# One weight part of the neighbour one-hot is multiplied on GpSimd instead of VectorE

## The chip, the cores and the metric

The kernel runs on one core of one Trainium2 chip. The core has TensorE (matmuls), VectorE, ScalarE, GpSimd and SyncE (which here only issues DMAs); they run their own instruction streams and meet at semaphores. The metric is the device time of one execution in microseconds (us); less is better. In the rows PE is TensorE, PEld its weight loads, DVE is VectorE, ACT is ScalarE and POOL is GpSimd.

## What is computed

Four graph layers run over 3125 nodes with 128 features, with a residual addition and a layer norm after each. There are 103125 edges, sorted by target. The change lies in the second layer, in the sum over the neighbours with edge weights:

```python
msg = feat[edge_src] * edge_weight[:, None]
neigh_sum = jax.ops.segment_sum(msg, edge_dst, num_segments=n)
deg = jax.ops.segment_sum(jnp.ones_like(edge_weight), edge_dst, num_segments=n)
h_neigh = neigh_sum / jnp.maximum(deg, 1.0)[:, None]
h_neigh = h_neigh @ W_neigh.T
rst = feat @ W_self.T + b_self + h_neigh
```

## The kernel before

All is done with dense matmuls. The nodes are 25 tiles (`NT`) of 128. For the neighbour layer the kernel builds a weighted adjacency matrix tile by tile and multiplies the node features with it. A column of this matrix is one target node. The sources of its edges stand in lists of up to 64 slots; two nodes share a column of 128 partitions, so there are 13 pairs (`PAIRS`) of tiles with 128 columns each, the last one shorter. A source's number is split into a low part (0 to 127) and a high part (tile 0 to 24). `wlists` has five lists: the low part, the high part, and the edge weight as three bfloat16 numbers whose sum is the float32 weight.

The unit of work is a **batch** of 8 columns (`CB`), 200 in all (`NBAT`), built by `neigh_batch` in two buffers `b`:

- `high_hot` (L692, VectorE): 8 x 25 = 200 columns of bfloat16, 1 where the high part fits. It writes part 0 of `hot_high` and signals `high_ready`.
- `low_hot` (L687, VectorE): for 6 of the 8 columns 128 values each, 768 columns, into `hot_low`. The other two are made by ScalarE (`low_hots`, L1093 and L1097), which signals `low_ready`.
- the multiplication (L865, VectorE): part 0 times each of the three weight parts gives parts 1 to 3 of `hot_high`, 600 columns. It signals `hot_ready`.

All three VectorE instructions read two operands in SBUF and write to SBUF. VectorE waits for `hot_used` before it fills a buffer again, so it is at most two batches ahead of TensorE.

A **group** is two batches, 16 columns. TensorE's `group` (L1369) waits for `hot_ready` and `low_ready` of each batch and does 48 small matmuls for it (8 columns x 2 nodes x 3 parts), then signals `hot_used`. ScalarE copies the result out of PSUM (L1076) into `AW`. Between two groups TensorE multiplies the features of some node tiles with the columns of the pair before (`neigh`, L1401, float32), and at a pair's end come the copy L1136, the product with the weights L1415 and VectorE's `take` (L753, L795, L798). In the first pair, TensorE does the layer's product with `W_self` in these gaps instead.

The order on each engine is the order of the code, with hardware loops (`Fori`) over two batches on VectorE and over two pairs on TensorE. GpSimd's stream has 25 gathers early in the program (L511), then the wait for the last layer's table, then 808 gathers (L503). In the neighbour layer it has nothing to do. SyncE's queue carries nothing of the batches.

Of the kernel before, what the change touches and what calls it, by code (L numbers as in the profile page):

```python
# [21 lines left out]
ALU = mybir.AluOpType  # L22
# [3 lines left out]
P = 128  # L26
N = 3125
NT = -(-N // P)
# [14 lines left out]
CB = 8  # L43
# [4 lines left out]
NBAT = NGRP * CG // CB  # L48
# [53 lines left out]
def quick_program(nc, a, out, verdict, sems):  # L102
    with ExitStack() as ctx:
        def sb(name, shape, dt=F32):
            return ctx.enter_context(nc.sbuf_tensor("quick_" + name, shape, dt))

        def sem(name):
            return sems.enter_context(nc.semaphore("quick_" + name))
# [15 lines left out]
        hot_high = sb("hot_high", [P, 2, 4, CB * NT], BF16)  # L124
# [50 lines left out]
        wlists = T3[:, :, :, :].rearrange("p a b c -> p (a b c)")[:, 0:5 * COLS].rearrange("p (k m) -> p k m", k=5)  # L175
# [64 lines left out]
        squared = sem("squared")  # L240
        low_ready = sem("low_ready")
        high_ready = sem("high_ready")
        hot_ready = sem("hot_ready")
        hot_used = sem("hot_used")
        grp_free = sem("grp_free")
# [235 lines left out]
        def wide(ap, n):  # L481

            return ap.unsqueeze(2).broadcast_to([ap.shape[0], ap.shape[1], n])
# [14 lines left out]
        @block.gpsimd  # L498
        def _(pool):
            def gather(r, out_of, table, arrived):  # L500
                pool.sem_inc(scr, 1)
                for t in range(U):
                    pool.indirect_dma_start(out=out_of(r, t), out_offset=None, in_=table[:, :],  # L503
                                            in_offset=bass.IndirectOffsetOnAxis(ap=idx[:, r, t:t + 1], axis=0)
                                            ).then_inc(arrived[r], 16)


            pool.wait_ge(rows_ready, 1)
            pool.wait_ge(table_in, 8 * 16)
            for j in range(NT):  # L510
                pool.indirect_dma_start(out=RAW[:, j, :], out_offset=None, in_=rows_d[:, :],  # L511
                                        in_offset=bass.IndirectOffsetOnAxis(ap=row_i[:, 1, j:j + 1], axis=0)
                                        ).then_inc(lists_in, 16)

            pool.wait_ge(xw_out, 16 * item_count["last"])

            def rows_of(r, k):

                pool.wait_ge(gathered_used, k)
                pool.wait_ge(idx_ready, k)  # L520
                gather(r, lambda r, t: G[:, r, t, :], table_d, rows_got)

            with pool.Fori(0, NU // 3) as i:
                for r in range(3):
                    rows_of(r, i * 3 + (r + 1))
            rows_of(0, NU - 1)
            rows_of(1, NU)
# [3 lines left out]
        def _(v):  # L531
# [8 lines left out]
            tt, ts = v.tensor_tensor, v.tensor_scalar  # L540
# [150 lines left out]
            def high_hot(b, m, lists):  # L691
                return tt(hot_high[:, b, 0, :].rearrange("p (c j) -> p c j", c=CB),  # L692
                          iota_b[:, 0:NT].unsqueeze(1).broadcast_to([P, CB, NT]),
                          wide(lists[:, 1, bass.ds(m, CB)], NT), ALU.is_equal)
# [165 lines left out]
            def neigh_batch(b, at, m):  # L860
                v.wait_ge(hot_used, at + 1)
                high_hot(b, m, wlists).then_inc(high_ready, 1)
                low_hot(b, m, wlists, CB - CA_WEIGHT)
                v.wait_ge(high_ready, at + 1)
                tt(hot_high[:, b, 1:4, :].rearrange("p k (c j) -> p k c j", c=CB),  # L865
                   hot_high[:, b, 0:1, :].rearrange("p k (c j) -> p k c j", c=CB).broadcast_to([P, 3, CB, NT]),
                   wlists[:, 2:5, bass.ds(m, CB)].unsqueeze(3).broadcast_to([P, 3, CB, NT]),
                   ALU.mult).then_inc(hot_ready, 1)

            k_self = first_item["self"]  # L870
# [339 lines left out]
        def _(pe):  # L1210
# [135 lines left out]
            for m in range(10):  # L1346
                k, half = m // 2, m % 2
# [10 lines left out]
            def group(g, b0, first, parts):  # L1358

                pe.wait_ge(grp_free, first)  # L1360
                for b in range(2):
                    pe.wait_ge(hot_ready, b0 + b)
                    pe.wait_ge(low_ready, b0 + b + 1)
                    for c in range(CB):
                        at = (b * CB + c) * NT
                        for h in range(2):
                            sl = slice(h * SLOTS, (h + 1) * SLOTS)
                            for n_p, part in enumerate(parts):
                                ins = mm(ps[:, 4 + 2 * g + h, at:at + NT], hot_low[sl, b, c * P:(c + 1) * P],  # L1369
                                         hot_high[sl, b, part, c * NT:(c + 1) * NT],  # L1370
                                         start=(n_p == 0), stop=(n_p == len(parts) - 1))
                    ins.then_inc(hot_used, 1)
# [705 lines left out]
def build(nc, a, out):  # L2078

    with ExitStack() as sems:  # L2080
        verdict = sems.enter_context(nc.sbuf_tensor("verdict", [1, 1], I32))
        quick_program(nc, a, out, verdict, sems)
        general_program(nc, a, out, verdict, sems)
# [23 lines left out]
```

## Time and profile before

| | us |
|---|---|
| median of three runs | 3050.4 |
| lowest and highest | 3049.07, 3056.45 |
| the profiled execution | 3049.74 |
| its span | 3047.4 |

Over the span TensorE's matmuls are busy 2420.3 us (79%), VectorE 1380.2 (45%), ScalarE 654.4 (21%), GpSimd 807.6 (27%). These shares are means over stages that differ: the adjacency matrix and the first layer until about 730 us, the neighbour layer until 1206, five layers with the plain adjacency matrix until 1967, and the last layer with its gathers until the end. What a change in one stage is worth is read in that stage.

The mean granted clock of TensorE is 0.76 of full speed. In a stretch, 1.00 is 2.4 GHz and 0.50 is 1.2 GHz.

### The profile page before, as it was taken

To read this page: it belongs to the slowest core of one execution; us is meant where nothing else is said; L and a number is where in the kernel's file an instruction comes from. 1 tells how busy PE (TensorE), PEld (TensorE's weight loads), DVE (VectorE), ACT (ScalarE), POOL (GpSimd) and SP (SyncE) were. 2 spreads that over 40 slices of the span, in tenths; PEclk is the share of its full clock that TensorE was granted. 3 is DMA by queue.
4 is the path that set the end of the run, shared out by engine and by line. 5 is a ranking of instruction groups with operands and counts; after the bars stand their busy time and mean duration, and the time that the engine had idled before them with its cause. 6 is when DMAs were issued, how large, how long until landed. Compare 5 with 4: busy or idle time off the path is not lost.

```text
span 3047.4 us, 61400 instructions
## 1 busy us (share of the span) xinstructions
PE 2420.3 (79%) x23968; PEld 1816.1 (60%) x23968; DVE 1380.2 (45%) x2793; ACT 654.4 (21%) x1485; POOL 807.6 (27%) x837
## 2 busy tenths in 40 slices
PE   6848889986988887999999999767765656677774
PEld 4636654444777776964555554467665556666764
DVE  8488864688789997960000010222222222222224
ACT  0124448201577774001110120100000000000000
POOL 0300000000000000000000000077777777777773
PEclk8555569998689998999999999855568786555555
DMA  3300000256000000200000000122222222222221
GB/s 90 44 28 0 0 14 1 79 177 109 3 4 4 4 3 7 58 28 1 1 1 1 1 1 1 30 59 57 59 58 58 58 57 58 59 58 58 59 58 43
DMA packets 98832, 113.21 MB, mean 37 GB/s; under 512 B 35812, under 2 KB 70153, under 8 KB 98395
## 3 DMA queue, kind: packets, MB, share of 16 engines
q0 software_dynamic: 27056, 56.28, 7.2%
q1 hardware_dynamic: 71598, 54.25, 6.7%
q8 instruction: 149, 2.44, 0.4%
q14 instruction: 29, 0.24, 0.0%
HBM read 104.84 MB, written 7.27 MB: 37 GB/s over the span
## 4 chain that ended last, share of the span: by engine, by line
PE 43%; POOL 23%; issue 16%; DVE 13%; DMA 2%; DVEq 1%; ACT 0%; POOLq 0%; SPq 0%; ACTq 0%
POOL quick_big L503 23%; PE quick_ps L1331 22%; PE quick_ps L1464 4%; PE quick_ps L1282 3%; PE quick_ps L1380 3%; DVE quick_hot_high L865 3%; PE quick_ps L1369 3%; PE quick_ps L1401 2%; PE quick_ps L1289 2%; DVE quick_hot_high L708 1%; PE quick_ps L1284 1%; DMA quick_big<-quick_low 1%; DVE quick_big L578 1%; DVE quick_hot_high L692 1%; PE quick_ps L1246 1%
## 5 line engine op out<-in xcount | busy, mean ns | idle before, releaser
L503 POOL DMA_INDIRECT quick_big<-quick_table,quick_idx x808 | 783.5, 970 | 2070.6 <-DVE quick_idx L958 1824.5
L1502 PE MATMUL quick_ps<-quick_big 128*128 128x128 f32 x1616 | 383.3, 411 | 324.2 <-DVE quick_big L970 288.4
L1502 PEld LDWEIGHTS quick_ps<-quick_big 128*128 128x128 f32 x1616 | 327.2, 301 | 378.4 <-DVE quick_big L970 314.8
L1331 PE MATMUL quick_ps<-quick_A,quick_T 128*128 128x512 fp8e4 (+1 forms) x2625 | 533.5, 359 | 15.4 <-DVE quick_T L737 15.4
L1331 PEld LDWEIGHTS quick_ps<-quick_A,quick_T 128*128 128x128 bf16 x2625 | 224.8, 99 | 266.2 <-issue 34.2
L1508 PEld LDWEIGHTS quick_ps<-quick_big 128*128 128x128 f32 x1616 | 335.2, 315 | 0.0
L1508 PE MATMUL quick_ps<-quick_big 128*128 128x76 f32 x1616 | 333.5, 395 | 0.0
L966 DVE COPY quick_idx<-quick_src_e 128x8 int32 (+1 forms) x98 | 16.9, 172 | 578.9 <-DMA quick_big<-quick_table,quick_idx 578.9
L970 DVE TENSOR_TENSOR quick_big<-quick_big,quick_ps 128x512 f32<-128x512 f32 x202 | 138.9, 688 | 230.6 <-PE quick_ps L1502 212.1
L1199 ACT COPY quick_big<-quick_ps 128x128 f32<-128x128 f32 x101 | 26.9, 266 | 1005.1 <-PE quick_ps L1496 1005.1
L578 DVE TENSOR_TENSOR quick_big<-quick_const,quick_rel_e 128x608 f32<-128x608 f32 (+1 forms) x303 | 231.0, 788 | 2.7 <-PE quick_ps L1246 1.4
L1369 PE MATMUL quick_ps<-quick_hot_high,quick_hot_low 64*128 64x25 bf16 x9600 | 154.9, 173 | 90.2 <-DVE quick_hot_high L865 73.3
L1380 PE MATMUL quick_ps<-quick_hot_high,quick_hot_low 128*128 128x50 bf16 x1600 | 185.2, 275 | 36.0 <-DVE quick_hot_high L708 28.2
L1331 PE MATMUL quick_ps<-quick_A,quick_big 128*128 128x512 fp8e4 (+1 forms) x1050 | 205.5, 357 | 0.0
L1369 PEld LDWEIGHTS quick_ps<-quick_hot_high,quick_hot_low 64*128 64x128 bf16 x9600 | 137.2, 95 | 112.9 <-issue 86.3
L1380 PEld LDWEIGHTS quick_ps<-quick_hot_high,quick_hot_low 128*128 128x128 bf16 x1600 | 149.5, 149 | 71.8 <-issue 67.2
L687 DVE TENSOR_TENSOR quick_hot_low<-quick_iota_b,quick_T 128x768 bf16<-128x768 bf16 x200 | 189.9, 950 | 0.1
L1401 PE MATMUL quick_ps<-quick_big,quick_T 128*128 128x128 f32 x1250 | 182.9, 306 | 0.0
L1010 ACT COPY quick_PTc<-quick_ps 128x512 f32<-128x512 f32 (+1 forms) x70 | 38.0, 542 | 659.9 <-PE quick_ps L1331 648.5
L1401 PEld LDWEIGHTS quick_ps<-quick_big,quick_T 128*128 128x128 f32 x1250 | 166.4, 214 | 7.4 <-issue 5.3
L1093 ACT ACTIVATE quick_T<-quick_iota_b,quick_T 128x128 bf16<-128x128 bf16 x400 | 139.0, 395 | 122.8 <-PE quick_ps L1369 112.3
L1331 PEld LDWEIGHTS quick_ps<-quick_A,quick_big 128*128 128x128 bf16 x1050 | 92.3, 99 | 108.8 <-issue 6.8
(197 smaller groups left out, 2415.0 us busy)
## 6 DMA issues: line engine op xcount, KB each, us to landing
quick_big<-quick_low SPq DMA_DIRECT2D x101, 256.0 KB, 3.8
quick_big<-quick_table,quick_idx POOLq DMA_INDIRECT x808, 2.5
quick_big<-in_edge_attr_dram SPq DMA_DIRECT2D x200, 64.0 KB, 1.8
quick_wlist<-quick_big SPq DMA_DIRECT2D x1, 2080.0 KB, 6.8
quick_T<-quick_wlist SPq DMA_DIRECT2D x1, 2080.0 KB, 16.4
quick_table<-quick_T SPq DMA_DIRECT2D x6, 256.0 KB, 2.2
out_dram<-quick_X SPq DMA_DIRECT2D x1, 1536.0 KB
quick_big<-in_dst_dram SPq DMA_DIRECT2D x2, 402.5 KB
```

Source lines behind the costliest of these rows:

```text
L503: pool.indirect_dma_start(out=out_of(r, t), out_offset=None, in_=table[:, :], in_offset=bass.IndirectOffsetOnAxis(ap=idx[:, r, t:t + 1], a ...
L578: return tt(to, iota[:, 0:WIN].unsqueeze(1).broadcast_to([P, U, WIN]), wide(rel_e[:, bass.ds(u * U, U)], WIN), ALU.is_equal)
L687: return tt(hot_low[:, b, 0:n_c * P].rearrange("p (c l) -> p c l", c=n_c), iota_b[:, :].unsqueeze(1).broadcast_to([P, n_c, P]), wide(lists ...
L970: tt(sl, sl, ps[:, 7, :].rearrange("p (t f) -> p t f", t=4), ALU.mult).then_inc(msg_ready, 1)
L1093: ins = act.activation(squares[:, c * P:(c + 1) * P], iota_b[:, :], ACT.Square, bias=minus_low[:, bass.ds(m * ca + c, 1)])
L1331: ins = mm(p_bank(k)[:, 0:wide_n], parts[:, j, part, :], A8[:, j, c * P:c * P + wide_n], start=(j == 0 and part == 0), stop=(j == NT - 1 a ...
L1369: ins = mm(ps[:, 4 + 2 * g + h, at:at + NT], hot_low[sl, b, c * P:(c + 1) * P], hot_high[sl, b, part, c * NT:(c + 1) * NT], start=(n_p == ...
L1380: ins = mm(ps[:, 4 + r, c * 2 * NT:(c + 1) * 2 * NT], low[:, c, :], high[:, c, :], start=True, stop=True)
L1401: ins = mm(p_bank(k0 + par)[:, i * P:(i + 1) * P], T[:, j, :], AW[:, 2 * par + i, j, :], start=False, stop=False, skip_group_check=True)
L1464: ins = mm(ps[0:EK + 1, b, bass.ds(col, WIN)], eas[:, r, t, :], hot_d[:, r, t, :], start=False, stop=False, skip_group_check=True)
L1502: ins = mm(ps[:, 7, t * P:(t + 1) * P], ea_t[:, r, :], EWB[:, 4 * h + t, :], start=True, stop=True)
L1508: ins = mm(ps[:, b, bass.ds(col, WIN)], G[:, r, t, :], hot_d[:, r, t, :], start=False, stop=False, skip_group_check=True)
```

## The change

The third weight part is taken out of VectorE's multiplication, which has parts 1 and 2 left (400 columns instead of 600). GpSimd multiplies part 0 with the third weight list into part 3, 200 columns per batch, in a loop of its own over the 200 batches, ahead of its wait for the last layer's table. It starts a batch when `high_ready` has counted it and signals `third_ready`; TensorE waits for that too.

```diff
+        third_ready = sem("third_ready")
...
+            def third_part(b, m, k):
+                pool.wait_ge(high_ready, k)
+                pool.tensor_tensor(hot_high[:, b, 3, :].rearrange("p (c j) -> p c j", c=CB),
+                                   hot_high[:, b, 0, :].rearrange("p (c j) -> p c j", c=CB),
+                                   wide(wlists[:, 4, bass.ds(m, CB)], NT), ALU.mult).then_inc(third_ready, 1)
+
+            with pool.Fori(0, NBAT // 2) as i:
+                for b in range(2):
+                    third_part(b, (i * 2 + b) * CB, i * 2 + (b + 1))
...
-                tt(hot_high[:, b, 1:4, :].rearrange("p k (c j) -> p k c j", c=CB),
-                   hot_high[:, b, 0:1, :].rearrange("p k (c j) -> p k c j", c=CB).broadcast_to([P, 3, CB, NT]),
-                   wlists[:, 2:5, bass.ds(m, CB)].unsqueeze(3).broadcast_to([P, 3, CB, NT]),
+                tt(hot_high[:, b, 1:3, :].rearrange("p k (c j) -> p k c j", c=CB),
+                   hot_high[:, b, 0:1, :].rearrange("p k (c j) -> p k c j", c=CB).broadcast_to([P, 2, CB, NT]),
+                   wlists[:, 2:4, bass.ds(m, CB)].unsqueeze(3).broadcast_to([P, 2, CB, NT]),
                    ALU.mult).then_inc(hot_ready, 1)
...
                     pe.wait_ge(hot_ready, b0 + b)
+                    pe.wait_ge(third_ready, b0 + b)
                     pe.wait_ge(low_ready, b0 + b + 1)
```

The lines behind the addition have higher numbers in the changed kernel: L692 becomes L703, L687 L698, L865 L876, L1369 L1381, and L503 L504. The GpSimd multiplication is L518.

VectorE in the first two batches of the neighbour layer before, with the last instruction of the layer norm ahead of them (each row is the instruction's number, line, operation, what it writes and reads, and its shape):

```order
424 L811 TENSOR_SCALAR quick_T<-quick_X,quick_mv,quick_sd 128x128 x25
425 L692 TENSOR_TENSOR quick_hot_high<-quick_iota_b,quick_T 128x200
426 L687 TENSOR_TENSOR quick_hot_low<-quick_iota_b,quick_T 128x768
427 L865 TENSOR_TENSOR quick_hot_high<-quick_hot_high,quick_T 128x600
428 L692 TENSOR_TENSOR quick_hot_high<-quick_iota_b,quick_T 128x200
```

And in the changed kernel at the same place:

```order
424 L822 TENSOR_SCALAR quick_T<-quick_X,quick_mv,quick_sd 128x128 x25
425 L703 TENSOR_TENSOR quick_hot_high<-quick_iota_b,quick_T 128x200
426 L698 TENSOR_TENSOR quick_hot_low<-quick_iota_b,quick_T 128x768
427 L876 TENSOR_TENSOR quick_hot_high<-quick_hot_high,quick_T 128x400
428 L703 TENSOR_TENSOR quick_hot_high<-quick_iota_b,quick_T 128x200
```

The order stays; only the third instruction of a batch is shorter.

GpSimd before, between the early gathers and the loop of the last layer (`ISA` and `REGISTER_ALU` are waits and index arithmetic):

```order
6 L511 DMA quick_A<-quick_rows,quick_row_i 128x256 x25
7 L523 UNCONDITIONAL_BRANCH
8 L523 ISA
9 L503 DMA quick_big<-quick_table,quick_idx 128x128 x8
10 L519 REGISTER_ALU
```

And in the changed kernel, where a loop over two batches stands between them:

```order
6 L512 DMA quick_A<-quick_rows,quick_row_i 128x256 x25
7 L522 UNCONDITIONAL_BRANCH
8 L522 ISA
9 L518 ISA x2
10 L518 TENSOR_TENSOR quick_hot_high<-quick_hot_high,quick_T 128x200
11 L517 REGISTER_ALU
12 L518 ISA
13 L518 TENSOR_TENSOR quick_hot_high<-quick_hot_high,quick_T 128x200
14 L522 REGISTER_ALU
15 L522 COMPARE_AND_BRANCH
```

The loop runs 100 times; the gathers of the last layer come behind it.

## Rows read from the trace of the kernel before

**Rows 1.** Busy time by stretch: PE, PEld, DVE, ACT, POOL, clock, DMA, GB/s
```profile
748.00:1206.00 458.00, 381.31 (x11035) 340.53 (x11036) 391.71 (x678) 320.84 (x819) 0.00 (x0) 0.84 0.01 3
748.00:804.00 56.00, 53.02 (x893) 40.81 (x893) 33.36 (x53) 29.38 (x75) 0.00 (x0) 0.50 0.01 2
804.00:1168.00 364.00, 294.54 (x9385) 268.08 (x9386) 333.51 (x574) 272.72 (x698) 0.00 (x0) 0.89 0.02 4
```

**Rows 2.** Timeline within a pair: start, duration, engine, line, operation [idle before]
```profile
849.91 0.36 DVE L692 TENSOR_TENSOR quick_hot_high<-quick_iota_b,quick_T 128x200 bf16<-128x200 bf16 x1
...
850.12 0.78 PE L1369 MATMUL quick_ps<-quick_hot_high,quick_hot_low 64*128 64x25 bf16 x48 [0.78 <-DVE quick_hot_high L865]
850.19 0.95 DVE L687 TENSOR_TENSOR quick_hot_low<-quick_iota_b,quick_T 128x768 bf16<-128x768 bf16 x1
...
850.83 1.60 PE L1401 MATMUL quick_ps<-quick_big,quick_T 128*128 128x128 f32 x12
851.05 0.78 DVE L865 TENSOR_TENSOR quick_hot_high<-quick_hot_high,quick_T 128x600 bf16<-128x600 bf16 x1
851.06 0.69 ACT L1093 ACTIVATE quick_T<-quick_iota_b,quick_T 128x128 bf16<-128x128 bf16 x2 [0.28 <-PE quick_ps L1369]
851.75 0.36 DVE L692 TENSOR_TENSOR quick_hot_high<-quick_iota_b,quick_T 128x200 bf16<-128x200 bf16 x1
851.78 0.51 ACT L1097 ACTIVATE quick_hot_low<-quick_T,quick_const 128x256 bf16<-128x256 bf16 x1
...
852.20 0.86 ACT L1076 COPY quick_big<-quick_ps 128x400 f32<-128x400 f32 x2
...
853.80 0.78 PE L1369 MATMUL quick_ps<-quick_hot_high,quick_hot_low 64*128 64x25 bf16 x48 [0.66 <-DVE quick_hot_high L865]
...
854.51 2.05 PE L1401 MATMUL quick_ps<-quick_big,quick_T 128*128 128x128 f32 x16
...
855.43 0.36 DVE L692 TENSOR_TENSOR quick_hot_high<-quick_iota_b,quick_T 128x200 bf16<-128x200 bf16 x1
```

**Rows 3.** Waits from 810 to 1140 us: total, times, longest
```profile
PE quick_ps L1369 <- DVE quick_hot_high L865: 47.2, 69, 2.1
DVE quick_hot_high L692 <- PE quick_ps L1369: 24.7, 16, 2.5
...
ACT quick_T L1093 <- ACT quick_hot_low L1097: 8.6, 43, 0.2
```

**Rows 4.** Timeline behind the border between two pairs
```profile
873.73 1.47 PE L1369 MATMUL quick_ps<-quick_hot_high,quick_hot_low 64*128 64x25 bf16 x96 [3.42 <-issue]
...
875.66 3.76 PE L1401 MATMUL quick_ps<-quick_big,quick_T 128*128 128x128 f32 x16
```

**Rows 5.** All instructions of L865: shortest, median, longest in ns
```profile
L865 DVE TENSOR_TENSOR quick_hot_high<-quick_hot_high,quick_T x200: 771/774/778, 748.4 to 1196.6; 128x600 bf16<-128x600 bf16 x100
```

**Rows 6.** Groups of VectorE, 810 to 1140 us: busy, mean ns, idle before
```profile
L687 DVE TENSOR_TENSOR quick_hot_low<-quick_iota_b,quick_T 128x768 bf16<-128x768 bf16 x157 | 149.1, 950 | 0.1
...
L865 DVE TENSOR_TENSOR quick_hot_high<-quick_hot_high,quick_T 128x600 bf16<-128x600 bf16 x157 | 121.6, 774 | 0.0
...
L692 DVE TENSOR_TENSOR quick_hot_high<-quick_iota_b,quick_T 128x200 bf16<-128x200 bf16 x157 | 56.5, 360 | 27.2 <-PE quick_ps L1369 24.7
```

**Rows 7.** Groups of GpSimd over the whole span
```profile
L503 POOL DMA_INDIRECT quick_big<-quick_table,quick_idx x808 | 783.5, 970 | 2070.6 <-DVE quick_idx L958 1824.5 <-issue 245.4 <-PE quick_ps L1508 0.6
...
L2098 POOL MEMSET const-uint8-127<- 128x1 uint8 x1 | 0.1, 121 | 0.0
...
L2098 POOL MEMSET const-float32-0.0<- 128x1 f32 x1 | 0.1, 101 | 0.2 <-issue 0.2
```

**Rows 8.** Timeline of the last layer: GpSimd and VectorE at once
```profile
2506.64 0.95 POOL L503 DMA_INDIRECT quick_big<-quick_table,quick_idx  x1 [0.31 <-issue]
2506.68 0.79 DVE L578 TENSOR_TENSOR quick_big<-quick_const,quick_rel_e 128x608 f32<-128x608 f32 x1
```

**Rows 9.** Timeline: GpSimd's first gather of the last layer
```profile
1971.78 1.39 POOL L503 DMA_INDIRECT quick_big<-quick_table,quick_idx  x1 [1824.54 <-DVE quick_idx L958]
```

## The prediction

> **What bounds the kernel now.** I read the busy time by stretch first. The neighbour layer takes 748 to 1206 us, 458 of the span's 3047.4 us, and GpSimd does nothing in it [rows 1]. Its first 56 us belong to TensorE: it is busy 53.02 of 56 us at a granted clock of 0.50 (1.2 GHz), while VectorE is busy 33.36 us. From 804 to 1168 us it is the other way round: VectorE is busy 333.51 of 364 us (92%), TensorE 294.54 (81%), ScalarE 272.72 (75%) [rows 1]. The change touches nothing outside these 458 us, so the rest of the program is counted at its present time.
>
> The timeline shows one group of 16 columns, which is two batches [rows 2]. For each batch VectorE runs three instructions back to back: the high one-hot (L692, 0.36 us), six columns of the low one-hot (L687, 0.95), and the multiplication by three weight parts (L865, 0.78). It starts the next batch 1.84 us after the last (849.91, 851.75, and two batches later 855.43), so a group costs 3.68 us. TensorE idles 0.78 and 0.66 us for L865 in the two groups that these rows touch. The waits say the same of the long stretch from 810 to 1140 us: TensorE lost 47.2 us to L865, VectorE lost 24.7 us to TensorE [rows 3]. The latter is lost near the borders between column pairs: TensorE is idle for 3.42 us there, starts 96 matmuls at once at 873.73, and then its 16 float32 matmuls of L1401 take 3.76 us at the lower clock, against 2.05 us in the middle of a pair [rows 2, 4].
>
> So **VectorE's batch sets the pace from 804 us on**: 200 batches in all [rows 5], 16 of them in the first pair, where TensorE hides everything, which leaves 184 on the path.
>
> **The change part by part.** *The shorter multiplication.* L692 has 200 columns in 0.360 us, L687 768 columns in 0.950, so a column costs 0.590 / 568 = 1.04 ns, and the 600 of L865 should take 0.950 − 168 × 0.00104 = 0.775; the row says 0.774 [rows 6]. With 400 columns it takes 0.774 − 0.208 = 0.57 us. If nothing else changed, the batch would take 1.63 us: −0.21 us.
>
> *The GpSimd instruction.* One of 128x200 per batch. The trace has no such GpSimd instruction. Its cheapest rows are memsets of one column at 0.10 to 0.12 us; its others are the gathers of L503 at 0.97 us, with 0.30 us of issue between them [rows 7, 8]. The lower bound is 0.11 us and 200 columns at VectorE's rate of 1.04 ns, together 0.32 us; the upper bound is the gather's 0.97. Neither row is near, so I take the middle, 0.65 us. As an instruction beside VectorE's it would be hidden: it may start when L692 ends, and L687 and the shorter L865 still take 0.86 + 0.57 = 1.4 us, which covers even 0.97 and a wake-up of 0.1 to 0.3 us. If GpSimd took more than 1.4 us per batch, it would itself be what TensorE waits for.
>
> *What it takes from VectorE.* This decides the case. Both engines would now read the same tiles (the high one-hot and the weight lists) at the same time, and no row shows such a stretch. The price lies between nothing and the whole duration of the GpSimd instruction. The nearest rows speak for nothing: the gather at 2506.64 takes 0.95 us with VectorE's L578 running through it, and L578 takes 0.79, where the rate above gives 608 columns 0.783 [rows 8]. But a gather only makes descriptors; it streams no 128-partition operand, so it is a weak witness. I take the **whole** duration: the two take turns. Then the back-to-back start is also lost where GpSimd comes in between. VectorE now starts an instruction 0.09 us before the last one's end (L687 starts at 850.19 and lasts 0.95, L865 starts at 851.05) [rows 2]. Per batch: −0.21 + 0.65 + 0.09 = +0.53 us, so 2.37 us instead of 1.84.
>
> The Trainium skill speaks against this change here. Its page "SBUF — State Buffer", section "Who interferes with whom", says that VectorE and GpSimd share one pair of SBUF ports as an exclusive lock held for a whole instruction, and that a VectorE instruction with two SBUF inputs contends with a GpSimd instruction that reads SBUF; all three instructions of a batch are of that kind. By it the turn-taking is certain, and without it the batch would be 1.63 us. The page "GPSIMD Engine Reference", section 3.1, gives 4497 ns for a two-input float32 operation of 2048 columns on GpSimd, an estimate of 0.44 us for 200 columns, 0.55 us with the memset's 0.11. By that the sum below would be 3110 us. No run here shows either yet.
>
> *The third semaphore.* TensorE waits for third_ready ahead of low_ready in each batch. What is queued behind that wait is the batch's 48 matmuls, the other batch, and L1401; VectorE's and ScalarE's next instructions wait for those matmuls through hot_used. One more wait that is already met costs nothing that a row can price, since TensorE idles at this place anyway [rows 2]. GpSimd's loop stands before its wait for the table; the first gather starts at 1971.78 us, long after, and is not delayed [rows 9].
>
> *What swallows a part.* VectorE's idle time of 24.7 us for 157 batches is 24.7 × 184 / 157 = 29 us on the path [rows 3, 6]. A slower VectorE arrives later at TensorE's late groups and waits less. I count two thirds, −19 us; all of it, −29, goes with the dear end.
>
> **Sum.** 184 × 0.53 = +98, less 19, is +78 us. The profiled execution took 3049.7 us (span 3047.4 and 2.3 around it), 0.7 below the median of 3050.4, so I add to it: **3128 us**. With 0.32 us for GpSimd: 184 × 0.20 − 19 = +18, 3068 us. With 0.97: 184 × 0.85 − 29 = +127, 3177 us.
>
> **The rivals.**
> *No turns: faster.* If the two engines run freely beside each other, VectorE's group falls to 3.26 us, and another engine becomes the bound. ScalarE's round in a group is L1093 to L1097 twice, 0.72 + 0.51 each, plus L1076 at 0.86, plus 0.20 us of its own wait: about 3.5 us. TensorE's is 0.78 + 0.78 and 2.05 or 1.60 for L1401, 3.2 to 3.6 [rows 2, 3]. So a group falls from 3.68 to about 3.46, and 92 groups give −20 us: 3030 us. For it: the gather beside L578, and that GpSimd is idle. Against it: both read large tiles of the same memory. Faster than before holds as long as GpSimd takes under 0.2 us a batch from VectorE. Chance 0.20.
> *Turns by element.* If VectorE is only slowed for a half of GpSimd's time, a batch changes by −0.21 + 0.33 = +0.12, 184 × 0.12 − 19 = +3 us: 3053 us. Chance 0.13, about 0.09 of it within the band of no change.
> *TensorE's clock falls too.* A group of 4.74 us leaves TensorE busy for 3.4 of it (72%), with gaps near 1 us. It fell to 1.2 GHz so far after a gap of 3.42 us, not after those of 0.7 to 0.9 [rows 2, 4]. At 1.2 GHz its group is 1.47 for 96 matmuls and 3.76 for 16 of L1401 (14 on average: 3.3), with 0.3 of issue about 5.1 us, more than VectorE's 4.74: 92 × 0.35 = +32 on the forecast, 3160 us. Chance 0.15.
> *The change does not do what it says* would be a GpSimd instruction so late that VectorE, two batches ahead, always stops for it: a group would be 2 × 1.63 for VectorE, 0.65 for GpSimd and 0.78 for TensorE's first batch with some 0.2 of signals, 4.9 us, close to the forecast's 4.74; it belongs to the forecast's own spread.
>
> **How the numbers follow.** The forecast has 0.52 (3068 to 3177 us), turns by element 0.13, the clock 0.15, no turns 0.20. The band of no change is 0.3%, 9 us, which is about what a measurement of this kernel can tell. Faster: 0.20. Same: 0.09. Slower: 0.52 + 0.15 + 0.04 = 0.71. The range must leave out at most 0.2: from 3030 (half of the faster case below it) to 3185 us (a little above the dear end, with most of the clock case).
>
> **What would show it.** In the profile after, L876 (the multiplication) should have 400 columns and 0.57 us where it runs alone. If the engines take turns, VectorE's instructions become longer or start later just where a GpSimd instruction runs, starts of L703 lie some 2.4 us apart, and the stage ends near 1284 instead of 1206 us. If they don't, L703's starts lie 1.63 to 1.75 us apart, and ScalarE and TensorE lose their idle time. If it is the clock, the granted clock of the long stretch falls from 0.89 towards 0.5. The stages before 748 us and the ones behind the neighbour layer keep their lengths. The forecast fails if GpSimd's instruction is outside 0.32 to 0.97 us, or if the first use of it costs a start-up on the path.

## The result: 0.8% slower, and the profile after

The changed kernel takes 3073.9 us (median of 4 runs, 3066.8 to 3078.2), the kernel before 3049.7 us in the same comparison. The ratio is 1.0077 with an interval of [1.0063, 1.0091]: slower by some 24 us, where 78 were forecast. The profiled execution has a span of 3073.4 us, 26.0 more than before.

The busy time of the first pair and of the long stretch behind it, in the changed kernel, in the columns of [rows 1]:

```profile
748.00:804.00 56.00, 50.08 (x805) 38.52 (x806) 35.34 (x54) 28.18 (x70) 16.33 (x16) 0.50 0.01 3
804.00:1168.00 364.00, 288.45 (x8829) 262.42 (x8824) 328.28 (x536) 256.12 (x654) 163.72 (x160) 0.83 0.01 3
```

In the same 364 us GpSimd is now busy for 163.72, VectorE still for 90%, and TensorE gets fewer instructions done (8829 for 9385) at a granted clock of 0.83 instead of 0.89. The first pair takes 57.6 us from its first batch to the second pair's, instead of 57.1.

The timeline within a pair of the changed kernel answers to [rows 2]; only VectorE and GpSimd are shown:

```profile
854.42 0.35 DVE L703 TENSOR_TENSOR quick_hot_high<-quick_iota_b,quick_T 128x200 bf16<-128x200 bf16 x1
...
854.70 0.94 DVE L698 TENSOR_TENSOR quick_hot_low<-quick_iota_b,quick_T 128x768 bf16<-128x768 bf16 x1
855.04 0.98 POOL L518 TENSOR_TENSOR quick_hot_high<-quick_hot_high,quick_T 128x200 bf16<-128x200 bf16 x1 [0.97 <-DVE quick_hot_high L703]
...
855.57 0.88 DVE L876 TENSOR_TENSOR quick_hot_high<-quick_hot_high,quick_T 128x400 bf16<-128x400 bf16 x1
...
856.38 0.35 DVE L703 TENSOR_TENSOR quick_hot_high<-quick_iota_b,quick_T 128x200 bf16<-128x200 bf16 x1
```

A batch starts every 1.96 us (854.42, 856.38), where it was 1.84. The three ends are to be read together. The low one-hot L698 ends at 855.64, as long as ever. The GpSimd instruction ends 0.38 us later, at 856.02. The multiplication L876 starts to be counted at 855.57 and ends at 856.45, 0.43 us after GpSimd; its 400 columns at 1.04 ns are 0.42 us. So it streams only when GpSimd is through.

The groups of the changed kernel from 810 to 1140 us, which answer to [rows 6], and the waits, which answer to [rows 3]:

```profile
L518 POOL TENSOR_TENSOR quick_hot_high<-quick_hot_high,quick_T 128x200 bf16<-128x200 bf16 x147 | 150.5, 1024 | 180.3 <-DVE quick_hot_high L703 180.3
...
L698 DVE TENSOR_TENSOR quick_hot_low<-quick_iota_b,quick_T 128x768 bf16<-128x768 bf16 x147 | 139.1, 946 | 0.1
...
L876 DVE TENSOR_TENSOR quick_hot_high<-quick_hot_high,quick_T 128x400 bf16<-128x400 bf16 x147 | 130.3, 887 | 0.0
```

```profile
PE quick_ps L1381 <- DVE quick_hot_high L876: 60.1, 59, 4.6
DVE quick_hot_high L703 <- PE quick_ps L1381: 28.8, 21, 2.2
```

The multiplication has a third fewer columns and takes longer than before: 0.887 us for 0.774. At the rate of the prediction it would be 0.57 without GpSimd; the surplus is 0.32 us. TensorE waits more for VectorE than in [rows 3] (60.1 for 47.2 us), and VectorE does not wait less for TensorE (28.8 for 24.7 us, in fewer batches).

### The profile page after: what moved, and what is told of

Its sections match the earlier page's. It is cut to its first block, busy times and chain, and to the rows that moved or that the text cites. A ratio compares the mean times of both kernels' runs of the same rounds, so it can differ in the third digit from the quotient of the medians.

```text
span 3073.4 us, 62510 instructions
## 1 busy us (share of the span) xinstructions
PE 2443.1 (79%) x23968; PEld 1834.7 (60%) x23968; DVE 1401.8 (46%) x2793; ACT 654.6 (21%) x1485; POOL 1009.9 (33%) x1037
## 4 chain that ended last, share of the span: by engine, by line
PE 45%; POOL 22%; issue 16%; DVE 13%; DMA 2%; DVEq 1%; ACT 0%; POOLq 0%; SPq 0%
POOL quick_big L504 22%; PE quick_ps L1342 22%; PE quick_ps L1476 4%; PE quick_ps L1293 3%; DVE quick_hot_high L876 3%; PE quick_ps L1392 3%; PE quick_ps L1413 3%; PE quick_ps L1381 3%; PE quick_ps L1300 2%; PE quick_ps L1295 1%; PE quick_ps L1257 1%; DVE quick_hot_high L719 1%; DMA quick_big<-quick_low 1%; DVE quick_hot_high L703 1%; DVE quick_big L589 1%
## 5 line engine op out<-in xcount | busy, mean ns | idle before, releaser
L504 POOL DMA_INDIRECT quick_big<-quick_table,quick_idx x808 | 781.3, 967 | 1020.6 <-DVE quick_idx L969 774.7
L518 POOL TENSOR_TENSOR quick_hot_high<-quick_hot_high,quick_T 128x200 bf16<-128x200 bf16 x200 | 204.6, 1023 | 873.1 <-DVE quick_hot_high L703 873.1
L1381 PE MATMUL quick_ps<-quick_hot_high,quick_hot_low 64*128 64x25 bf16 x9600 | 154.9, 174 | 102.5 <-DVE quick_hot_high L876 93.8
L1381 PEld LDWEIGHTS quick_ps<-quick_hot_high,quick_hot_low 64*128 64x128 bf16 x9600 | 137.9, 95 | 125.7 <-issue 104.6
L1413 PE MATMUL quick_ps<-quick_big,quick_T 128*128 128x128 f32 x1250 | 194.0, 318 | 0.0
L698 DVE TENSOR_TENSOR quick_hot_low<-quick_iota_b,quick_T 128x768 bf16<-128x768 bf16 x200 | 189.3, 946 | 0.1
L1413 PEld LDWEIGHTS quick_ps<-quick_big,quick_T 128*128 128x128 f32 x1250 | 176.8, 226 | 7.6 <-issue 5.5
L876 DVE TENSOR_TENSOR quick_hot_high<-quick_hot_high,quick_T 128x400 bf16<-128x400 bf16 x200 | 177.3, 887 | 0.0
```

Source lines behind the costliest of these rows:

```text
L518: pool.tensor_tensor(hot_high[:, b, 3, :].rearrange("p (c j) -> p c j", c=CB), hot_high[:, b, 0, :].rearrange("p (c j) -> p c j", c=CB), w ...
L698: return tt(hot_low[:, b, 0:n_c * P].rearrange("p (c l) -> p c l", c=n_c), iota_b[:, :].unsqueeze(1).broadcast_to([P, n_c, P]), wide(lists ...
L876: tt(hot_high[:, b, 1:3, :].rearrange("p k (c j) -> p k c j", c=CB), hot_high[:, b, 0:1, :].rearrange("p k (c j) -> p k c j", c=CB).broadc ...
L1413: ins = mm(p_bank(k0 + par)[:, i * P:(i + 1) * P], T[:, j, :], AW[:, 2 * par + i, j, :], start=False, stop=False, skip_group_check=True)
```

## The experiments

The theory is **turns**: GpSimd's reading of SBUF and a VectorE instruction with two operands in SBUF exclude each other, and the one that comes second waits. Against it stand: the 400-column form is slow by itself; the shared tile is the reason; any GpSimd instruction disturbs; GpSimd slows VectorE evenly while it runs. All times are medians, and so are the differences in us; the ratio with its interval is against the kernel before on the same chip.

### Gain without the price

```diff
-                tt(hot_high[:, b, 1:4, :].rearrange("p k (c j) -> p k c j", c=CB),
+                tt(hot_high[:, b, 1:3, :].rearrange("p k (c j) -> p k c j", c=CB),
...
-                    group(g % 2, q * (P // CB) + (2 * g + 1), q * (P // CG) + (g + 1), (1, 2, 3))
+                    group(g % 2, q * (P // CB) + (2 * g + 1), q * (P // CG) + (g + 1), (1, 2, 1))
```

VectorE's multiplication is that of the change, and GpSimd has no loop. The kernel leaves out the third weight part: TensorE takes the first part a second time in its place, so that its 48 matmuls per batch stay.

> Leaves out the third weight part: VectorE multiplies two parts (400 columns), GpSimd does nothing, and TensorE takes the first part a second time in place of the third, so its 48 matmuls per batch stay. This is the change's gain without GpSimd's work. Theory turns (GpSimd and VectorE take turns at SBUF; GpSimd holds VectorE up by 0.32 us per batch): the multiplication takes 0.57 us as against 0.885 in the changed kernel, VectorE's batch 1.63 us, ScalarE and TensorE become the bound at about 3.46 us per group: -20 us against before, between -10 and -38. Rival (the 400-column form itself is slow, 0.885 us, whatever GpSimd does): the batch takes 1.96 us and the time is about +24 us.

3031.9 us, ratio 0.994 [0.9915, 0.9964]. The group of the multiplication in this kernel:

```profile
L865 DVE TENSOR_TENSOR quick_hot_high<-quick_hot_high,quick_T 128x400 bf16<-128x400 bf16 x165 | 93.4, 566 | 0.0
```

The form alone takes 0.566 us, as worked out. The gain of the shorter multiplication is there, 20 us, and VectorE waits more for TensorE (42.2 us from 810 to 1140 us instead of 24.7). GpSimd's part of the changed kernel therefore costs some 44 us: 24 of loss and 20 of gain not had.

### The price alone

The kernel before with a GpSimd multiplication beside it that shares no tile that VectorE writes:

```diff
+            def third_part(b, m, k):
+                pool.wait_ge(high_ready, k)
+                pool.wait_ge(third_ready, k)
+                pool.tensor_tensor(spare[:, :].rearrange("p (c j) -> p c j", c=CB),
+                                   wlists[:, 2, 0:CB * NT].rearrange("p (c j) -> p c j", c=CB),
+                                   wide(wlists[:, 4, bass.ds(m, CB)], NT), ALU.mult).then_inc(third_ready, 1)
...
+                    pe.wait_ge(third_ready, b0 + b + 1)
```

> The kernel before, whole, with all three parts on VectorE, and besides a GpSimd multiplication of 200 columns per batch that reads only the constant weight lists and writes a spare tile nobody reads. TensorE waits for it as in the changed kernel. This is the price of GpSimd's instruction by itself, with no tile shared with VectorE's writes. Turns: L865 grows from 0.774 to about 1.09 us, the batch from 1.84 to 2.16, 184 x 0.32 = +59 us. Rival (VectorE is only held up because both touch the one-hot tile): L865 stays 0.774 us and the time within 5 us of before.

3109.7 us, ratio 1.0199 [1.0165, 1.0233], 57 us slower; 59 were expected.

```profile
L880 DVE TENSOR_TENSOR quick_hot_high<-quick_hot_high,quick_T 128x600 bf16<-128x600 bf16 x134 | 146.8, 1095 | 0.0
L521 POOL TENSOR_TENSOR quick_offs<-quick_T 128x200 bf16<-128x200 bf16 x134 | 137.6, 1027 | 194.4 <-DVE quick_hot_high L707 194.4
```

The 600-column multiplication takes 1.095 us instead of 0.774: the same 0.32 us. Neither engine touches a tile that the other writes, so the shared one-hot tile isn't the reason.

### A GpSimd instruction that only writes

The kernel is the one of the last experiment but for this:

```diff
-                pool.tensor_tensor(spare[:, :].rearrange("p (c j) -> p c j", c=CB),
-                                   wlists[:, 2, 0:CB * NT].rearrange("p (c j) -> p c j", c=CB),
-                                   wide(wlists[:, 4, bass.ds(m, CB)], NT), ALU.mult).then_inc(third_ready, 1)
+                pool.sem_inc(scr, 1)
+                pool.memset(spare[:, :], 0.0).then_inc(third_ready, 1)
```

> As e2, but GpSimd's instruction is a memset of the same 200 columns of the spare tile: it writes SBUF and reads nothing. Turns at the read side only (as the Trainium skill, page SBUF - State Buffer, section Who interferes with whom, says): L865 stays 0.774 us, the time within 5 us of before. Rival (any GpSimd instruction on SBUF holds VectorE up): L865 grows by the memset's length, 0.2 to 0.3 us, +35 to +55 us.

3056.4 us, ratio 1.0013 [0.9999, 1.0027].

```profile
L879 DVE TENSOR_TENSOR quick_hot_high<-quick_hot_high,quick_T 128x600 bf16<-128x600 bf16 x154 | 119.3, 774 | 0.0
```

VectorE's multiplication keeps its 0.774 us with a memset of the same 200 columns in every batch (0.27 us each). But the memset starts inside the low one-hot and is over before the multiplication starts, so the rows to look at are these:

```profile
853.16 0.95 DVE L701 TENSOR_TENSOR quick_hot_low<-quick_iota_b,quick_T 128x768 bf16<-128x768 bf16 x1
853.42 0.27 POOL L522 MEMSET quick_offs<- 128x200 bf16 x1 [1.57 <-DVE quick_hot_high L706]
854.03 0.78 DVE L879 TENSOR_TENSOR quick_hot_high<-quick_hot_high,quick_T 128x600 bf16<-128x600 bf16 x1
```

The memset runs from 853.42 to 853.69 while the low one-hot, with two operands in SBUF, streams until 854.11: neither waits, and the low one-hot's mean is 0.950 us as before. GpSimd's writes cost VectorE's instructions nothing here. The Trainium skill, page "SBUF — State Buffer", section "Who interferes with whom", says that a VectorE instruction with two SBUF inputs contends with a GpSimd instruction that reads SBUF and not with one that only writes it; these rows agree.

The median is 4 us above that of the kernel before, with a ratio of 1 just inside the interval. The profiled execution shows where they lie: the layer itself is 7 us longer, though no VectorE instruction is. More on this below.

### One operand of the one-hots in PSUM

```diff
+        iota_ps = psb[:, 3, 0:P]
...
+            if items[k][0] == "neigh":
+                return ps[:, 2, slot[k] * 256:slot[k] * 256 + 256]
...
-                high_hot(b, m, wlists).then_inc(high_ready, 1)
-                low_hot(b, m, wlists, CB - CA_WEIGHT)
+                high_hot(b, m, wlists, iota_b).then_inc(high_ready, 1)
+                low_hot(b, m, wlists, CB - CA_WEIGHT, iota_b)
...
+            v.wait_ge(*z_taken(k_self + item_count["self"] - 1))
+            link(v.tensor_copy(ps[:, 3, 0:P // 2], iota_b[:, :].bitcast(F32)))
...
-                        neigh_batch(b, i * 2 + (b + q * (P // CB)), (i * 2 + b) * CB + q * P)
+                        neigh_batch(b, i * 2 + (b + q * (P // CB)), (i * 2 + b) * CB + q * P, iota_ps)
...
-                pe.wait_ge(z_free_dve, q + (z_taken(k0 - 1)[1] - 1))
+                pe.wait_ge(z_free_dve, q + z_taken(k0 - 1)[1])
```

The ramp of numbers with which both one-hots are compared (`iota_b`) is copied into PSUM once, after the first pair. To make room for it, the products of two pairs share one PSUM bank, and TensorE waits for one `take` more. The multiplication still reads two operands in SBUF.

> The changed kernel, whole, but from the second column pair on the constant ramp that both one-hots are compared with lies in PSUM, so that VectorE's two one-hot instructions read only one operand from SBUF; the multiplication still reads two. For this the layer's products of two pairs share one PSUM bank, and TensorE waits for one take more. Turns: GpSimd need not wait for the 768-column one-hot to end; its instruction shortens from 1.02 us to 0.4 to 0.65 us and is over before the multiplication starts, which takes 0.57 us; the batch falls from 1.96 to 1.63 us unless PSUM costs VectorE more, and the time is -20 us against before, between -25 and 0. Rival (GpSimd slows VectorE evenly while it runs, or its instruction is simply 1.0 us long): GpSimd's instruction stays at 1.0 us, the multiplication at 0.885, and the time at +24 us or more.

3041.1 us, ratio 0.9965 [0.9953, 0.9978]: faster than the kernel before by 11 us, where 20 were expected, and faster than the changed one. The timeline of VectorE and GpSimd in this kernel, whose high one-hot is L707, low one-hot L702, multiplication L880 and GpSimd instruction L522:

```profile
854.45 0.36 DVE L707 TENSOR_TENSOR quick_hot_high<-quick_ps,quick_T 128x200 bf16<-128x200 bf16 x1
854.73 0.94 DVE L702 TENSOR_TENSOR quick_hot_low<-quick_ps,quick_T 128x768 bf16<-128x768 bf16 x1
...
854.99 0.52 POOL L522 TENSOR_TENSOR quick_hot_high<-quick_hot_high,quick_T 128x200 bf16<-128x200 bf16 x1 [1.02 <-DVE quick_hot_high L707]
...
855.59 0.56 DVE L880 TENSOR_TENSOR quick_hot_high<-quick_hot_high,quick_T 128x400 bf16<-128x400 bf16 x1
```

GpSimd's instruction starts at the same place of the batch as in the changed kernel, about 0.3 us into the low one-hot, but lasts 0.52 us instead of 1.02 and is over at 855.51, while the low one-hot still runs. The half microsecond that has gone was waiting for the low one-hot. The multiplication is back at 0.56 us. The rival that GpSimd's instruction is simply 1.0 us long, or slows VectorE evenly, falls: here both run at once and neither is longer. The first pair of this same execution, in which the one-hots still read SBUF, has the price:

```profile
805.65 0.89 DVE L880 TENSOR_TENSOR quick_hot_high<-quick_hot_high,quick_T 128x400 bf16<-128x400 bf16 x1
```

Two controls, the kernel before with GpSimd idle, say that the PSUM operand and the shared bank are not what brought the gain. First the kernel before with both of them:

```diff
+        iota_ps = psb[:, 3, 0:P]
...
-                high_hot(b, m, wlists).then_inc(high_ready, 1)
+                high_hot(b, m, wlists, iota_b).then_inc(high_ready, 1)
```

> Control of e4: the kernel before, whole, with the ramp in PSUM from the second pair on and the shared product bank, GpSimd idle. In e4 the two one-hots took as long from PSUM (0.945 us for 768 columns) as from SBUF, so here the batch should stay 1.84 us and the time within 10 us of before; if the ramp in PSUM itself brought the gain of e4, this kernel would be 10 us or more faster than before. The difference e4 minus e5 is what GpSimd's share is worth once it needn't take turns: -10 to -25 us.

3051.6 us, ratio 1.0005 [0.999, 1.002]. Its two one-hots:

```profile
L691 DVE TENSOR_TENSOR quick_hot_low<-quick_ps,quick_T 128x768 bf16<-128x768 bf16 x158 | 149.4, 945 | 0.1
...
L696 DVE TENSOR_TENSOR quick_hot_high<-quick_ps,quick_T 128x200 bf16<-128x200 bf16 x157 | 56.4, 359 | 28.1 <-PE quick_ps L1375 25.3
```

They take what they took from SBUF. Then only the shared bank:

```diff
+            if items[k][0] == "neigh":
+                return ps[:, 2, slot[k] * 256:slot[k] * 256 + 256]
...
-                pe.wait_ge(z_free_dve, q + (z_taken(k0 - 1)[1] - 1))
+                pe.wait_ge(z_free_dve, q + z_taken(k0 - 1)[1])
```

> Second control of e4: the kernel before, whole, with only the shared product bank (TensorE waits for one take more before it writes the product of a pair). Either it is the reason why e4 gained 11 us where e1 gained 20, then this kernel is 3 to 12 us slower than before; or it costs nothing (within 3 us) and the rest of e4 lies in the ramp or in GpSimd.

3050.3 us, ratio 0.9999 [0.998, 1.0018]. Neither moves the time.

### How long GpSimd holds VectorE up

A second GpSimd multiplication per batch in the changed kernel:

```diff
+                pool.wait_ge(spare_done, k)
+                pool.tensor_tensor(spare[:, :].rearrange("p (c j) -> p c j", c=CB),
+                                   hot_high[:, b, 0, :].rearrange("p (c j) -> p c j", c=CB),
+                                   wide(wlists[:, 3, bass.ds(m, CB)], NT), ALU.mult).then_inc(spare_done, 1)
```

> The changed kernel, whole, with a second GpSimd multiplication of 200 columns per batch, written to a spare tile ahead of the needed one. Turns: each GpSimd multiplication takes about 0.37 us from VectorE, in whichever VectorE instruction it meets, so a batch grows from 1.96 to about 2.3 us: +24 and 184 x 0.35 = 64 makes +88 us against before. Rival (only a start-up of GpSimd's is paid once per batch, the second follows inside it): under +35 us.

3130.5 us, ratio 1.0259 [1.0223, 1.0296], 81 us slower than before for 88 expected. The timeline of this kernel (L712 high one-hot, L707 low one-hot, L885 multiplication, L524 and L527 GpSimd):

```profile
854.64 0.94 DVE L707 TENSOR_TENSOR quick_hot_low<-quick_iota_b,quick_T 128x768 bf16<-128x768 bf16 x1
854.90 1.06 POOL L524 TENSOR_TENSOR quick_offs<-quick_hot_high,quick_T 128x200 bf16<-128x200 bf16 x1 [0.41 <-DVE quick_hot_high L712]
855.51 0.88 DVE L885 TENSOR_TENSOR quick_hot_high<-quick_hot_high,quick_T 128x400 bf16<-128x400 bf16 x1
855.93 0.85 POOL L527 TENSOR_TENSOR quick_hot_high<-quick_hot_high,quick_T 128x200 bf16<-128x200 bf16 x1
856.32 0.68 DVE L712 TENSOR_TENSOR quick_hot_high<-quick_iota_b,quick_T 128x200 bf16<-128x200 bf16 x1
```

The turns go one by one: low one-hot, GpSimd, multiplication, GpSimd, high one-hot. At each of them the instruction that had started to be counted first got the turn, so whether the engines alternate or the first to come is served can't be told from these rows. The second GpSimd instruction ends at 856.78, 0.39 us after the multiplication (856.39), and the high one-hot ends 0.22 us later, which is its 200 columns. The price lands on whichever two-operand instruction comes next: the high one-hot's mean grows from 0.357 to 0.594 us.

Then, beside the kernel before, twice the columns in one GpSimd instruction:

```diff
-                pool.tensor_tensor(spare[:, :].rearrange("p (c j) -> p c j", c=CB),
-                                   wlists[:, 2, 0:CB * NT].rearrange("p (c j) -> p c j", c=CB),
-                                   wide(wlists[:, 4, bass.ds(m, CB)], NT), ALU.mult).then_inc(third_ready, 1)
+                pool.tensor_tensor(spare[:, :].rearrange("p (c j) -> p c j", c=CB),
+                                   wlists[:, 2, 0:2 * CB * NT].rearrange("p (c j) -> p c j", c=CB),
+                                   wide(wlists[:, 4, bass.ds(m, CB)], 2 * NT), ALU.mult).then_inc(third_ready, 1)
```

> As e2 (the kernel before, whole, with a GpSimd multiplication beside it into a spare tile), with 400 columns on GpSimd instead of 200. It separates a fixed part of GpSimd's hold from a part per column. Turns with a hold that is all columns: 0.32 us becomes 0.64 us or more, VectorE's multiplication about 1.4 us, and the time +57 and 184 x 0.32 = 59, +116 us. A hold that is mostly fixed: under +85 us.

3157.5 us, ratio 1.035 [1.0315, 1.0386], 108 us slower.

```profile
L880 DVE TENSOR_TENSOR quick_hot_high<-quick_hot_high,quick_T 128x600 bf16<-128x600 bf16 x122 | 174.2, 1428 | 0.0
L521 POOL TENSOR_TENSOR quick_offs<-quick_T 128x400 bf16<-128x400 bf16 x122 | 165.9, 1360 | 167.2 <-DVE quick_hot_high L707 167.2
```

Without a GpSimd instruction the multiplication takes 0.774, with 200 columns 1.095, with 400 1.428: +0.321 and +0.333. So the hold grows with the columns, 1.6 to 1.7 ns each, and these three points leave no fixed part that VectorE feels.

### What is left of the gap, and a version with more on GpSimd

The kernel without the price gained 20 us, the one with the ramp in PSUM 11. To see whether the PSUM bank costs the rest, both were put together; as before, this kernel leaves out the third weight part:

```diff
-                    group(g % 2, q * (P // CB) + (2 * g + 1), q * (P // CG) + (g + 1), (1, 2, 3))
+                    group(g % 2, q * (P // CB) + (2 * g + 1), q * (P // CG) + (g + 1), (1, 2, 1))
...
+            link(v.tensor_copy(ps[:, 3, 0:P // 2], iota_b[:, :].bitcast(F32)))
```

> Leaves out the third weight part as e1 does (TensorE takes the first part twice, GpSimd idle), with the ramp in PSUM and the shared product bank of e4. e1 gained 20 us, e4 only 11. If the shared bank or the ramp costs e4 the rest, this kernel is at -11 us too (-7 to -15); if GpSimd's instruction and TensorE's wait for it cost it, this kernel is at -20 us (-16 to -25) as e1.

3030.0 us, ratio 0.9926 [0.9907, 0.9945]. It gains all 20 us. So some 10 us of the PSUM version belong to GpSimd's instruction or to TensorE's wait for it, although no VectorE instruction is longer.

The profiles say the same more sharply. Here is the length of the layer in each profiled execution, from the start of its first high one-hot to the start of the layer norm's first instruction (L805 in the kernel before), in us:

| kernel | layer | against before |
|---|---|---|
| before | 460.8 | |
| before, ramp in PSUM | 460.4 | −0.4 |
| before, shared bank | 460.4 | −0.4 |
| before, memset beside it | 468.1 | +7.3 |
| two parts, GpSimd idle | 438.7 | −22.1 |
| two parts, ramp in PSUM, GpSimd idle | 440.0 | −20.8 |
| changed, ramp in PSUM | 447.0 | −13.8 |
| changed | 486.3 | +25.5 |

The two controls repeat the kernel before to 0.4 us. Where GpSimd has an instruction in each batch that TensorE waits for, and that VectorE doesn't feel, the layer is some 6 to 7 us longer both times: +7.3 with the memset, all of it behind the first pair, and 447.0 for 440.0 with the ramp in PSUM, of which 5.7 lie behind the first pair. With the memset it is VectorE's wait for TensorE that has grown, over the layer from 34.1 to 43.2 us:

```profile
L706 DVE TENSOR_TENSOR quick_hot_high<-quick_iota_b,quick_T 128x200 bf16<-128x200 bf16 x200 | 72.0, 360 | 47.1 <-PE quick_ps L1384 43.2 <-DMA quick_T<-quick_wlist 2.7
```

The instruction and the semaphore weren't separated. The layer also starts later where GpSimd has its loop, at 749.6 to 756.0 us in the seven kernels with one and at 747.3 to 750.0 in the five without; no run shows why.

At last the PSUM version with 400 columns on GpSimd, 200 on VectorE, and one low one-hot column moved from ScalarE to VectorE:

```diff
-CA_WEIGHT = 2
+CA_WEIGHT = 1
...
+                pool.tensor_tensor(hot_high[:, b, 2:4, :].rearrange("p k (c j) -> p k c j", c=CB),
+                                   hot_high[:, b, 0:1, :].rearrange("p k (c j) -> p k c j", c=CB).broadcast_to([P, 2, CB, NT]),
+                                   wlists[:, 3:5, bass.ds(m, CB)].unsqueeze(3).broadcast_to([P, 2, CB, NT]),
+                                   ALU.mult).then_inc(third_ready, 1)
```

> e4, whole, with more on GpSimd: it multiplies with the second and third part (400 columns, 0.52 + 0.33 = 0.85 us, still under VectorE's one-hot of now 7 columns in 1.08 us, which reads one operand from SBUF), VectorE only with the first (0.36 us), and ScalarE makes one low one-hot column per batch instead of two. VectorE's batch should take 0.28 + 0.99 + 0.27 = 1.54 us, as against 1.63. If turns are taken only between instructions that read two SBUF operands, GpSimd delays nothing by more than 0.1 us a batch and the time is between -25 and -8 us against before, with TensorE the bound. Rival (GpSimd's share of SBUF reads costs VectorE in any case): batch above 1.84 us, time at or above before.

3037.2 us, ratio 0.9956 [0.994, 0.9973]. Of its rows:

```profile
L703 DVE TENSOR_TENSOR quick_hot_low<-quick_ps,quick_T 128x896 bf16<-128x896 bf16 x161 | 173.4, 1077 | 0.1
...
L522 POOL TENSOR_TENSOR quick_hot_high<-quick_hot_high,quick_T 128x400 bf16<-128x400 bf16 x161 | 138.0, 857 | 192.9 <-DVE quick_hot_high L708 192.9
...
L881 DVE TENSOR_TENSOR quick_hot_high<-quick_hot_high,quick_T 128x200 bf16<-128x200 bf16 x161 | 62.5, 388 | 0.0
```

GpSimd's 400 columns take 0.857 us under a one-hot of 1.077, and the multiplication takes 0.388 us, 0.03 more than the 0.36 of the high one-hot, which has as many columns. The interval overlaps that of the smaller PSUM version, so there is no proof that it is better; both beat the kernel before.

## Why the prediction was wrong

**The bound of the stage: right.** VectorE's batch of 1.84 us set the pace from the second pair on. The first pair swallowed the change: from the first batch to the second pair it takes 57.1 us before (747.25 to 804.34) and 57.6 after (749.55 to 807.10).

**The saving of 0.21 us per batch: right.** 0.566 us was measured alone.

**Turns instead of free running: right.** The prediction took them against its nearest rows, the gather beside L578 [rows 8]. Those rows bear on another kind of instruction: the gather did not lengthen L578, while a GpSimd multiplication lengthened VectorE's. The rule of the Trainium skill, page "SBUF — State Buffer", section "Who interferes with whom", was the better witness, and the runs agree with its turns and with its two conditions: GpSimd must read SBUF (the memset cost 0.00 us per VectorE instruction, the multiplication 0.32), and VectorE must read two SBUF operands (with one in PSUM both ran at once). That page has the hold last for the whole instruction. Measured by the rows it is shorter: GpSimd's instruction takes 0.52 us undisturbed and holds VectorE up for 0.32 of them.

**The size of the turn: this is the term that failed.** The prediction charged VectorE with 0.65 us, the middle of 0.32 and 0.97, for the duration of the GpSimd instruction, and 0.09 us for a lost back-to-back start, 0.74 in all. Measured are 0.32 us in all. The instruction's duration in the trace, 1.02 us, lies even above the upper bound, and undisturbed it is 0.52. Neither is the price. The price grows with its columns alone, so it is read as the time in which it streams them, with its start-up running while VectorE still has its turn. The 0.09 us are not lost either: L876 still starts to be counted 0.07 us before the low one-hot's end (855.57, 855.64). With it the batch is −0.21 + 0.32 = +0.11, 1.95 us for 1.95 to 1.97 measured, and 184 batches give +20 instead of +98.

The rival "turns by element" had a batch of +0.12 us, almost the measured one, but by luck. It would slow whatever runs on VectorE meanwhile, and the low one-hot beside GpSimd keeps its 0.946 us; GpSimd's own instruction is stretched to 1.02 us and VectorE's next one is held, which are turns.

**What swallows a part: wrong in sign.** −19 us was counted, since VectorE would wait less for TensorE. VectorE's idle time before its batches that TensorE ended is 34.1 us over the layer before and 40.5 after, +6; with the idle time of other causes it is 36.8 and 41.5 from the second pair on, +5. Here is the same row of both kernels, each over the whole layer, the one before and the one after:

```profile
L692 DVE TENSOR_TENSOR quick_hot_high<-quick_iota_b,quick_T 128x200 bf16<-128x200 bf16 x200 | 72.0, 360 | 40.5 <-PE quick_ps L1369 34.1 <-DMA quick_T<-quick_wlist 3.3
```

```profile
L703 DVE TENSOR_TENSOR quick_hot_high<-quick_iota_b,quick_T 128x200 bf16<-128x200 bf16 x200 | 71.3, 357 | 43.9 <-PE quick_ps L1381 40.5 <-DMA quick_T<-quick_wlist 2.0
```

Two causes are in the rows, and no run separates them. The first is what GpSimd's instruction and the third semaphore cost besides the hold: with the memset the same idle time grew by 9 us, while no VectorE instruction was longer. The second is TensorE's granted clock, which over the long stretch fell from 0.89 to 0.83; the two controls that keep the time of the kernel before have 0.86 there. Before, 16 float32 matmuls were slow only behind a border between pairs [rows 4]; after, they are so within a pair too, here behind idle gaps of 0.44 us at 1044.79 and 0.89 us at 1048.70:

```profile
1048.70 0.91 PE L1381 MATMUL quick_ps<-quick_hot_high,quick_hot_low 64*128 64x25 bf16 x48 [0.89 <-DVE quick_hot_high L876]
1049.54 2.95 PE L1413 MATMUL quick_ps<-quick_big,quick_T 128*128 128x128 f32 x16
...
1052.42 1.47 PE L1381 MATMUL quick_ps<-quick_hot_high,quick_hot_low 64*128 64x25 bf16 x96
1053.42 0.37 DVE L703 TENSOR_TENSOR quick_hot_high<-quick_iota_b,quick_T 128x200 bf16<-128x200 bf16 x1 [0.94 <-PE quick_ps L1381]
```

The same gaps do not always have this effect: behind one of 0.89 us at 894.07 the 16 matmuls take 2.05 us. Three pairs from 846 to 952 us cost 35.1 to 35.2 us each at a clock of 0.84 to 0.89; the next two cost 37.5 and 39.0 at 0.77 and 0.76; the three from 1028 to 1137 us cost 36.2 to 36.8 at 0.82 to 0.83. Before they cost 33.8 to 34.2, nearly all at 0.90. So the rival of the clock came in for a part of the pairs and not as a state of the whole layer.

The sum by the measured terms: from the second pair's first batch to the first subtraction of the layer norm (804.3 to 1209.0 us before, 807.1 to 1236.8 after) the time went from 404.7 to 429.7 us, +25.0. Of these VectorE's busy time is +20.6 (359.4 to 380.0) and its idle time +4.4. The 26.0 us between the two spans come out only with parts that the prediction's terms don't hold: the layer starts 2.3 us later, its first pair takes 0.5 more, and what follows the layer is 1.8 us shorter.

The wrong sign brought the forecast nearer to the result: without the −19 us it would have been +98 us, for 24 measured.

**The third semaphore: priced at nothing, and not shown to be free.** The two comparisons of the layer's length above put GpSimd's instruction and the wait for it at 6 to 7 us together. By whole executions it is 4 us with the memset, with an interval from 0 to 8, and 10 us with the ramp in PSUM. How much of that is in the +4.4 of the changed kernel is open.

**The faster rival's price** was right where it could be had: 3030 us was worked out for a group of 3.46 us, and 3031.9 and 3030.0 us were measured without GpSimd.

## What to carry to other kernels

When a part of a VectorE instruction with two SBUF operands is moved to GpSimd, add GpSimd's streaming time back to VectorE: here it saves 1.04 ns per column and costs 1.6 to 1.7, and at these rates no split pays. The offload begins to pay when VectorE's long instructions read one operand from PSUM: then GpSimd's work fits under them, and the kernel was 0.4% faster instead of 0.8% slower. Even then the extra engine in the chain was not free: it cost some 6 us of the layer, with every VectorE instruction at its own length. And don't read the price of such a turn from a busy time: an instruction's duration in the trace contains its waiting, so the ends of three neighbours say more than the length of one.

## What the runs showed of the hardware that was not expected

- A GpSimd multiplication of bfloat16 columns with two SBUF operands takes 0.52 us for 200 columns and 0.857 for 400 beside a one-hot that reads one operand from PSUM. An estimate from these two is 1.7 ns per column and about 0.18 us fixed. Of this, VectorE feels the columns alone.
- In the trace such an instruction shows 1.02 us when it has to wait for VectorE's turn to end. The wait is counted as busy.
- With two GpSimd instructions per batch, VectorE's and GpSimd's instructions took turns one by one, and each turn went to the one that had started to be counted first. The round took 2.28 us (starts of L707 at 854.64 and 856.92).
- A VectorE comparison takes the same time with one operand in PSUM (0.945 us for 768 columns) as with both in SBUF (0.950).
